# Dilated window attention: a second bank for weighted values, a third buffer of weights, output of two strips, and the turning moved behind the transposed scores

**Profiler page.** The page is one execution under the profiler, slowest core; times in us unless marked ns, Lnnn a source line. Parts: engine busy times, 40 slices in busy tenths (PEclk is TensorE's granted clock), DMA queues, the critical chain, the costliest instruction groups (busy, mean ns, idle before and its releaser), DMA issues.

```text
span 5028.1 us, 114078 instructions
## 1 busy us (share of the span) xinstructions
PE 4084.9 (81%) x35576; PEld 2460.1 (49%) x35576; DVE 3654.9 (73%) x7343; ACT 3097.6 (62%) x5980; POOL 2912.2 (58%) x3717
## 2 busy tenths in 40 slices
PE   2889888699488988779958998877985799886897
PEld 2366666344236665534424666653332466664343
DVE  4667766599677776569967776757996677665898
ACT  0478778455258877745535887864543588786454
POOL 1356668366336666746633666765662466685565
PEclk6999999899799999989979999999997999999998
DMA  4044433000114433300012443320001244332000
GB/s 157 13 91 94 92 84 78 36 25 25 57 26 96 91 90 85 86 22 25 25 48 46 92 92 92 82 79 12 25 25 48 60 93 92 89 82 66 21 25 22
DMA packets 474256, 313.22 MB, mean 62 GB/s; under 512 B 264932, under 2 KB 453344, under 8 KB 470240
## 3 DMA queue, kind: packets, MB, share of 16 engines
q1 hardware_dynamic: 473696, 306.31, 24.2%
HBM read 148.18 MB, written 74.60 MB: 44 GB/s over the span
## 4 chain that ended last, share of the span: by engine, by line
PE 47%; DVE 15%; issue 15%; ACT 14%; POOL 4%; SPq 2%; DMA 2%; DVEq 0%; ACTq 0%; POOLq 0%
PE bank L1013 7%; PE bank L1026 6%; PE bank L900 6%; PE bank L997 5%; PE bank L915 5%; DVE bank L1350 4%; PE bank L883 3%; ACT keys L1491 3%; DVE keys L1252 2%; ACT work L1454 2%; ACT work L1453 2%; POOL work L667 2%; ACT room L1460 2%; PE bank L830 2%; PE bank L811 2%
## 5 line engine op out<-in xcount | busy, mean ns | idle before, releaser
L667 POOL TENSOR_TENSOR work<-work 100x512 f16<-100x512 f32 x836 | 965.5, 1155 | 766.9 <-ACT work L1454 422.7
L1350 DVE SCALAR_TENSOR_TENSOR bank<-keys,dw_w,bank 128x512 f32<-128x512 f32 (+2 forms) x1696 | 1176.5, 704 | 99.5 <-PE bank L1013 45.7
L1230 DVE TENSOR_REDUCE mx<-bank 128x4 bf16<-128x400 f32 x836 | 479.9, 574 | 302.6 <-PE bank L856 287.9
L915 PE MATMUL bank<-n,qkv_w 128*128 128x512 f16 x2352 | 585.7, 387 | 71.7 <-DVE n L1217 40.1
L883 PE MATMUL bank<-work 100*128 100x65 f16 x10032 | 447.9, 194 | 227.2 <-DVE work L1240 157.4
L1013 PE MATMUL bank<-keys,room 128*128 128x512 f16 (+1 forms) x2304 | 544.0, 382 | 12.7 <-POOL keys L606 12.4
L883 PEld LDWEIGHTS bank<-work 100*128 100x128 f16 x10032 | 381.6, 97 | 343.5 <-issue 275.8
L1026 PE MATMUL bank<-room,keys 128*128 128x512 f16 (+2 forms) x1728 | 417.2, 383 | 158.7 <-POOL room L613 152.3
L1453 ACT ACTIVATE work<-bank 100x512 f16<-100x512 f32 x836 | 495.3, 593 | 28.2 <-PE bank L873 20.1
L1240 DVE TENSOR_TENSOR work<-bank,rec 64x128 f32<-64x128 f32 x1672 | 482.9, 289 | 40.4
L1460 ACT ACTIVATE room<-bank 4x512 f16<-4x512 bf16 x836 | 492.5, 589 | 20.2
(11 more groups left out here) (161 smaller groups left out, 7827.4 us busy)
## 6 DMA issues: line engine op xcount, KB each, us to landing
work<-vimg SPq DMA_DIRECT2D x836, 101.6 KB
vimg<-work SPq DMA_DIRECT2D x384, 130.0 KB, 2.6
room<-work SPq DMA_DIRECT2D x512, 64.0 KB, 2.0
room<-work SPq DMA_DIRECT2D x288, 72.0 KB, 2.1
g<-x_dram SPq DMA_DIRECT2D x8, 2048.0 KB, 10.0
room<-work SPq DMA_DIRECT2D x512, 32.0 KB, 2.0
room<-x_dram SPq DMA_DIRECT2D x56, 256.0 KB, 3.0
out_dram<-room SPq DMA_DIRECT2D x56, 256.0 KB, 2.1
```

The lines of the kernel that those rows point to most:

```text
L667: nc.gpsimd.tensor_tensor(ph[n % 2][:, 1], pb[n % 2], ph[n % 2][:, 0], ALU.subtract).then_inc(weights_low, 1)
L915: last = mm(to[:, :], qkv_w[:, s0, task.r - 1, k, col:col + P], n1[:, s1, k, y:y + (QB - 1) * r + 1:r, :], start=(m == 0), stop=(m == 5))
L1350: last = v.scalar_tensor_tensor(sums, win, dw_w[:, m, k:k + 1], sums, ALU.mult, ALU.add)
```

**Timings so far.**

| what | value |
|---|---|
| median of 3 runs | 5024.95 us (5024.91 to 5030.35) |
| the profiled execution's own time | 5029.95 us |
| its span in the profile | 5028.1 us |
| busy over the span: PE, PEld | 4084.9 us (81%), 2460.1 us (49%) |
| busy: DVE, ACT, POOL | 3654.9 us (73%), 3097.6 us (62%), 2912.2 us (58%) |
| mean granted TensorE clock | 0.93 |

**Reference program.**

```
n1 = layernorm(group_norm(x))                      # 4 x 256 channels x 64 x 64
for r in (1, 2, 3):                                # dilations
    q, k, v = split(conv1x1(n1, qkv_r))            # 8 heads of 32 channels
    s = einsum(q, unfold3(k, r)) * 32 ** -0.5      # 9 neighbours, distance r
    o = einsum(softmax(s over the 9), unfold3(v, r))
    t_r = x + o @ proj_r.T + proj_b_r
tr = relu(bn(conv1x1(cat(conv branch, t_1, t_2, t_3, pooled branch))))
out = x + tr + mlp(layernorm(tr))                  # 1x1, depthwise 3x3, 1x1
```

**Change tried.** The weighted values alternate between banks 6 and 7, and the turned quotient lies in the same bank behind them. The weights (`pb`, `ph`) have three buffers, the strip output (`attn`) two. The weighing moves from block n - 4 to n - 5 and the turning from n - 5 to n - 6 in a round; within the round the transposed scores now come first, then the turning, then the weighing. The weighing no longer waits for the division of the block before, but for the copy of the block two before. The two halves of a strip's projection stand in two rounds (blocks 6 and 7 of the next strip) in place of one (block 5). Four chunks of keys and values of the first dilation, not three, are made before the loop, and the others are due 5 blocks ahead, not 6.

```diff
-FIRST_CHUNKS = 3
-MADE_AHEAD = 6
+FIRST_CHUNKS = 4
+MADE_AHEAD = 5
-PROJECT_AT = 5
+PROJECT_AT = 6
-        taken |= {st.first, st.first + 1} | ({st.first + PROJECT_AT} if st.index else set())
+        taken |= {st.first, st.first + 1} | ({st.first + PROJECT_AT + t for t in range(CT)} if st.index else set())
-PROJECT_BY_BLOCK = {st.first + PROJECT_AT: st.index - 1 for st in STRIPS[1:]}
+PROJECT_BY_BLOCK = {st.first + PROJECT_AT + t: (st.index - 1, t) for st in STRIPS[1:] for t in range(CT)}
...
+        pv_out = [bank[6 + i][:, 0:PAIRS * 65] for i in range(2)]
+        turned = [bank[6 + i][:, 320:320 + P] for i in range(2)]
...
 def low_weights(b, n):                                  # POOL
-    pool.wait_ge(pv_ready, nth(b, max(n - 1, 0)))
+    pool.wait_ge(pv_ready, nth(b, max(n - 2, 0)))
-    nc.gpsimd.tensor_tensor(ph[n % 2][:, 1], pb[n % 2], ph[n % 2][:, 0], ALU.subtract)
+    nc.gpsimd.tensor_tensor(ph[n % 3][:, 1], pb[n % 3], ph[n % 3][:, 0], ALU.subtract)
...
 def weigh(b, n):                                        # PE
-    pe.wait_ge(norm_done, nth(b, n))
+    pe.wait_ge(at_copied, nth(b, max(n - 1, 0)))
-    last = mm(bank[6][:, j * 65:(j + 1) * 65], ph[n % 2][...], vb[n % NV][...])
+    last = mm(pv_out[n % 2][:, j * 65:(j + 1) * 65], ph[n % 3][...], vb[n % NV][...])
...
 def turn_out(b, n):                                     # PE
     pe.wait_ge(norm_done, nth(b, n + 1))
-    pe.wait_ge(at_copied, nth(b, n))
-    nc.tensor.transpose(bank[7][:, 0:P], an[:, n % 2]...)
+    nc.tensor.transpose(turned[n % 2], an[:, n % 2]...)
...
-for n in range(NB + 5):                                 # PE
+for n in range(NB + 6):
     ...
     if n in PROJECT_BY_BLOCK:
-        for t in range(CT):
-            make(b, FIND["p", 0, PROJECT_BY_BLOCK[n], t])
-    if 0 <= n - 4 < NB:
-        weigh(b, n - 4)
-    if 0 <= n - 5 < NB:
-        turn_out(b, n - 5)
+        make(b, FIND["p", 0, *PROJECT_BY_BLOCK[n]])
     if 0 <= n - 2 < NB:
         scores_t(b, BLOCKS[n - 2])
+    if 0 <= n - 6 < NB:
+        turn_out(b, n - 6)
+    if 0 <= n - 5 < NB:
+        weigh(b, n - 5)
...
                                                         # DVE
-        normalise(b, n - 4)
+        normalise(b, n - 5)
...
 def exps(b, n):                                         # ACT
-    act.wait_ge(pv_ready, nth(b, max(n - 1, 0)))
+    act.wait_ge(pv_ready, nth(b, max(n - 2, 0)))
...
 def copy_out(b, blk):                                   # ACT
-    if blk.turn == 0 and st_.index:
+    if blk.turn == 0 and st_.index > 1:
-            task = FIND["p", 0, st_.index - 1, t]
+            task = FIND["p", 0, st_.index - 2, t]
...
-nc = bacc.Bacc("TRN2", target_bir_lowering=False, num_devices=1)
+nc = bacc.Bacc("TRN2", target_bir_lowering=False, num_devices=1, dynamic_dma_scratch_size=2048)
```

More of the change, by code:

```diff
@@ L163 @@
 BEFORE_N = len(BEFORE)
-PROJECT_BY_BLOCK = {st.first + PROJECT_AT: st.index - 1 for st in STRIPS[1:]}
+PROJECT_BY_BLOCK = {st.first + PROJECT_AT + t: (st.index - 1, t) for st in STRIPS[1:] for t in range(CT)}
 for _n in range(NB):
     if _n in PROJECT_BY_BLOCK:
-        ALL += [Task("p", STRIPS[PROJECT_BY_BLOCK[_n]].r, PROJECT_BY_BLOCK[_n], t) for t in range(CT)]
+        ALL.append(Task("p", STRIPS[PROJECT_BY_BLOCK[_n][0]].r, *PROJECT_BY_BLOCK[_n]))
         BY_BLOCK.setdefault(_n, [])
@@ L265, in build @@
         room = sb("room", [P, 2 * 2 * PAIRS * NBMAX * 2 * NQ // 2])
-        work = sb("work", [P, NV * VROW + 2 * 2 * VROW + 2 * 512 + 2 * 512 + 2 * PAIRS * HD + 2 * CHUNK + 2 * NKB * PAIRS * NK // 2 + CT * NBMAX * NQ])
+        work = sb("work", [P, NV * VROW + 2 * 2 * VROW + 3 * 512 + 3 * 512 + 2 * PAIRS * HD + 2 * 2 * CHUNK + 2 * NKB * PAIRS * NK // 2 + CT * NBMAX * NQ])
         QW = PAIRS * NBMAX * 2 * NQ // 2
@@ L277, in build @@
         o += 2 * 2 * VROW
[L279 to L282, removed]
+        pb = [work[0:NK, o + i * 512:o + (i + 1) * 512] for i in range(3)]
+        o += 3 * 512
+        ph = [work[0:NK, o + i * 512:o + (i + 1) * 512].bitcast(F16).rearrange("p (s n) -> p s n", s=2) for i in range(3)]
+        o += 3 * 512
         an = work[:, o:o + 2 * PAIRS * HD].rearrange("p (i j c) -> p i j c", i=2, j=PAIRS)
         o += 2 * PAIRS * HD
-        attn = work[:, o:o + 2 * CHUNK].rearrange("p (a r w) -> p a r w", a=2, r=CH_ROWS)
-        o += 2 * CHUNK
+        attn = [work[:, o + i * 2 * CHUNK:o + (i + 1) * 2 * CHUNK].rearrange("p (a r w) -> p a r w", a=2, r=CH_ROWS) for i in range(2)]
+        o += 2 * 2 * CHUNK
         KBW = PAIRS * NK // 2
@@ L664, in low_weights @@
                 pool.wait_ge(exp_done, nth(b, n + 1))
-                pool.wait_ge(pv_ready, nth(b, max(n - 1, 0)))
+                pool.wait_ge(pv_ready, nth(b, max(n - 2, 0)))
                 pool.sem_inc(pool_passed, 1)
-                nc.gpsimd.tensor_tensor(ph[n % 2][:, 1], pb[n % 2], ph[n % 2][:, 0], ALU.subtract).then_inc(weights_low, 1)
+                nc.gpsimd.tensor_tensor(ph[n % 3][:, 1], pb[n % 3], ph[n % 3][:, 0], ALU.subtract).then_inc(weights_low, 1)
             KEYS_AHEAD = 5
@@ L879, in weigh @@
                 pe.wait_ge(vb_in[n % NV], b * (times * 16) + (n // NV + 1) * 16)
-                pe.wait_ge(norm_done, nth(b, n))
+                pe.wait_ge(at_copied, nth(b, max(n - 1, 0)))
                 for j in range(PAIRS):
                     for m, (s0, s1) in enumerate([(0, 0), (0, 1), (1, 0)]):
-                        last = mm(bank[6][:, j * 65:(j + 1) * 65], ph[n % 2][:, s0, j * P:(j + 1) * P], vb[n % NV][:, s1, j, :],
+                        last = mm(pv_out[n % 2][:, j * 65:(j + 1) * 65], ph[n % 3][:, s0, j * P:(j + 1) * P], vb[n % NV][:, s1, j, :],
                                   start=(m == 0), stop=(m == 2))
@@ L888, in turn_out @@
                 pe.wait_ge(norm_done, nth(b, n + 1))
-                pe.wait_ge(at_copied, nth(b, n))
-                nc.tensor.transpose(bank[7][:, 0:P], an[:, n % 2].rearrange("p j c -> p (j c)"), ident).then_inc(at_ready, 1)
+                nc.tensor.transpose(turned[n % 2], an[:, n % 2].rearrange("p j c -> p (j c)"), ident).then_inc(at_ready, 1)
             def make(b, task):
@@ L900, in make @@
                         last = mm(to[:, :], comp_w[:, task.r - 1, hp, task.part * P:(task.part + 1) * P],
-                                  attn[:, hp].rearrange("p r w -> p (r w)"), start=(hp == 0), stop=(hp == 1))
+                                  attn[task.at % 2][:, hp].rearrange("p r w -> p (r w)"), start=(hp == 0), stop=(hp == 1))
                 elif task.kind == "v":
@@ L1232, in normalise @@
             def normalise(b, n):
-                o_ = bank[6][:, 0:PAIRS * 65].rearrange("p (j c) -> p j c", j=PAIRS)
+                o_ = pv_out[n % 2].rearrange("p (j c) -> p j c", j=PAIRS)
                 dve.wait_ge(pv_ready, nth(b, n + 1))
@@ L1284, in attention @@
                     if n in PROJECT_BY_BLOCK:
-                        for t in range(CT):
-                            add(b, FIND["p", 0, PROJECT_BY_BLOCK[n], t])
-                    if 0 <= n - 4 < NB:
-                        normalise(b, n - 4)
+                        add(b, FIND["p", 0, *PROJECT_BY_BLOCK[n]])
+                    if 0 <= n - 5 < NB:
+                        normalise(b, n - 5)
                 for t in range(CT):
@@ L1451, in exps @@
                 act.wait_ge(st_ready, nth(b, n + 1))
-                act.wait_ge(pv_ready, nth(b, max(n - 1, 0)))
-                fn(ph[n % 2][:, 0], bank[4 + n % 2][0:NK, :], ACT.Exp, scale=HD ** -0.5)
-                fn(pb[n % 2], bank[4 + n % 2][0:NK, :], ACT.Exp, scale=HD ** -0.5).then_inc(exp_done, 1)
+                act.wait_ge(pv_ready, nth(b, max(n - 2, 0)))
+                fn(ph[n % 3][:, 0], bank[4 + n % 2][0:NK, :], ACT.Exp, scale=HD ** -0.5)
+                fn(pb[n % 3], bank[4 + n % 2][0:NK, :], ACT.Exp, scale=HD ** -0.5).then_inc(exp_done, 1)
             def copy_max(b, blk):
@@ L1467, in copy_out @@
                 act.wait_ge(at_ready, nth(b, n + 1))
-                if blk.turn == 0 and st_.index:
+                if blk.turn == 0 and st_.index > 1:
                     for t in range(CT):
-                        task = FIND["p", 0, st_.index - 1, t]
+                        task = FIND["p", 0, st_.index - 2, t]
                         act.wait_ge(made[task.index % 2], bank_count(b, task))
                 a = blk.col + blk.skip * st_.r
-                fn(attn[:, :, :, a:blk.col + (QB - 1) * st_.r + 1:st_.r],
-                   bank[7][:, 0:P].rearrange("p (e y x) -> p e y x", e=2, y=QB)[:, :, :, blk.skip:], ACT.Copy).then_inc(at_copied, 1)
+                fn(attn[st_.index % 2][:, :, :, a:blk.col + (QB - 1) * st_.r + 1:st_.r],
+                   turned[n % 2].rearrange("p (e y x) -> p e y x", e=2, y=QB)[:, :, :, blk.skip:], ACT.Copy).then_inc(at_copied, 1)
             def high_part(b, task):
@@ L1506, in attention @@
                     high_part(b, task)
-                for n in range(NB + 5):
+                for n in range(NB + 6):
```

(4 more changed lines are left out.)

**Outcome.** New time over old: 0.9602, so faster.

The kernel takes 4826.15 us (median of 4 runs, 4821.88 to 4827.14) against 5024.93 us for the kernel before on the same chip: a ratio of 0.9602, with a 95% interval of 0.9586 to 0.9619. 199 us, or 4.0%, are gone; 4900 us had been forecast. The profiled execution took 4825.77 us, with a span of 4823.9 us.

The account below looks back on a forecast made before the run. PE, less its waits, was taken to bound attention's first two dilations, with POOL close to it in the third. Gains of 72 and 68 us less 16 us of costs gave net 124 us: 4900 us, between 4830 and 4990.

Parts of the forecast that it names:

- That PE bounds the first two dilations, less its waits: Attention's first two dilations: PE is busy 91.41 of 100 us, no other engine above 81, so PE sets the time.
- the ceiling: PE's waits in attention, 64 us in a stretch of 188 blocks, 285 us over 836 blocks: the most that could come back.
- The third dilation: Strips of nine blocks there fall from 22.5 to 20.5 us: 2.0 us in each of 36 strips, 72 us.
- The first two dilations: In the other 128 blocks PE idles 34 us a batch; half comes back, 17 us, 68 over four batches.
- The two banks: Normalising no longer delays the weighing, but the turning still needs it: only waits shorter than the transposed scores' time go.
- The third buffer and the later weighing: In attention's pipeline, POOL gets a block of slack for its low weights; PE waited 17.6 us for them in 188 blocks.
- The split: Projection in two blocks, so POOL and ACT no longer stand still behind eight long matmuls; no separate size given.
- The costs: One more round to drain the pipeline and four tasks made before attention: about 4 us a batch, 16 in all.
- The way to the other side: Normalising's wait moves to the turning, squeezed tasks delay ACT and DVE, nothing comes back: 5055 us; chance of slower 0.12.

**Why the prediction missed.**

The main cause of the outcome: the projection of a finished strip, eight long f32 matmuls in the profile, no longer stands on end in one round but as four and four in two rounds (which takes a second strip output). At the old pace and with one bank this, with the larger buffers that go with it, turned 5030 us into 4874 us, 156 us; undone alone in the changed kernel it cost 82 us (4908 against 4826 us). The second cause is that the weighing no longer waits for the division of the block before. Beside the split, the second bank alone does that (4874 to 4817 us, 57 us) and the new pace and order alone do it too (4874 to 4828 us, 47 us); both together give 4826 us, so that whichever comes second adds nothing. The new plan of tasks gains nothing (5030 us).

The prediction said 4900 us, with a range from 4830 us; it was 4826 us. Point by point:

**That PE bounds the first two dilations, less its waits,** held: in the hundred us from 400 PE is now busy 96.09 us. But the sum of the waits, 285 us, was called the ceiling. It was not the whole of it: of the 204 us between the spans, 46 are busy time of PE, for the same 35,576 matmuls. The twelve matmuls of a weighing last 0.19 us each and take 0.53 us together, so they overlap while they follow each other; a wait may let them run out and start anew, and that would count as busy. This is not shown, and one run speaks against it as the whole account: with the new plan and the two banks PE waited less than with the plan alone, but was busy 19 us more (4093.8 against 4075.0 us). What the busy time follows is the split: it fell by 27 us with one bank (4075.0 to 4047.9), by 47 us with two at the old pace (4093.8 to 4047.2) and by 29 us in the changed kernel (4067.6 to 4039.0). Why stays open. The Trainium skill ("Perfetto Trace Analysis", Identifying the Most-Contended Engine) warns that matmul busy time is no good measure of how close a kernel is to its roofline, as pipelined instructions look smaller in the trace. By that, the trace agrees: the busy time shrank by 46 us with no work taken away.

**The third dilation** was forecast at 20.5 us a strip, down from 22.5; strips without other tasks take 20.7 us. The stage of the first batch fell by 10.2 us rather than 18: the new plan moves more making of keys and values into it (14 tasks, not 8), and six tasks of about 1.5 us fill that difference. The strip's size was right, and that POOL and PE end close together: POOL rose to 92.47 us busy in a hundred, PE to 87.04.

**The first two dilations are the step that failed.** The forecast was that PE idles 34 us in them in each batch and that half comes back, 68 us over four batches. Measured in the first batch, these stages fell from 408.7 to 355.7 us, 53 us. Ten tasks of about 1.5 us left them for the front and the third dilation, some 15 us; about 38 us remain, some 150 over four batches, where 68 were forecast. The term was short three times over. The stretch it was read from was quieter than the stage: over both dilations PE idled 48 us, not 34. Two thirds of it came back, not half: 31 us. And 22 us more came from busy time, of which the moved tasks are about two thirds. Most of the idle time came back by the split: with the new plan alone these stages still idled 48.7 us, with plan and split 25.3 us, in the changed kernel 17.1 us. Part of the stage's loss before was one event near its end: ACT waited 7.9 us for the store of values, PE 7.5 us behind it, and the granted clock of that dilation was 0.97; after, it is 1.00. With the new plan alone ACT's longest wait for that store is 2.5 us and the clock is 1.00, and PE's idle time in these stages is no smaller, so this is not where the missing time lies.

**The two banks** were said to take the division out of the weighing's way. True at the old order, 72 us without the split and 57 us with it; not in the kernel as changed, where putting one bank back cost under 2 us (4827.85 us), because the turning, now ahead of the weighing, waits for the same division. The prediction saw that the turning still needs it, and did not see that this makes the second bank redundant.

**The third buffer and the later weighing** were said to give POOL a block of slack. They do (against the kernel with the old pace and order, the weighing's wait for POOL goes from 49 us to none), and beside the second bank it is worth nothing: that kernel takes 4817 us. The slack is spent at the next wait, before the turning, and before the scores of a PE that now runs ahead of keys and queries.

**The split** was named for POOL and ACT, and had no price of its own beyond a share of the projection's wait for a free bank, 13.2 us in the stretch read. That wait was its largest single piece: two projections on end need both task banks at once, and with the new plan alone the second waited 48.8 us in 68 waits for DVE to free one. The rest of its 156 us, in the waits of other matmuls and in PE's busy time, was not in the sum.

**The costs**, 16 us, were less than half of what they came to: in the first batch the stretch from the first task to the first scores grew from 29.0 to 36.7 us, and the drain after the last scores from 16.0 to 17.3 us, 9 us a batch, or 36 over four. It offsets a part of the term that was too small above, by luck.

The way to the other side, in which the division's wait merely moves and nothing comes back, did not happen: the wait that moved to the turning is 73.6 us where 157.4 stood.

**What to carry to other kernels.**

In a loop like this, in which each engine runs its program in order, one long job on PE cost more than its own length: ACT stood still behind it for 3.48 us in one round, and it asked for two free banks at once. Try to cut it and put the pieces into different rounds before deepening the pipeline; here the cut was worth 82 to 156 us, the depth with its new order 47 us without a second bank and nothing with one. Of two changes that free the same wait (a second bank, another order), only one paid here: look which wait stands first in program order, and for the same semaphore. And price a stage by its whole extent in the profile, not by a hundred microseconds of it.

**What was not expected of the hardware.**

PE's busy time was not a constant of the work: over these kernels, with the same 35,576 matmuls, it went from 4093.8 us (new plan and two banks) down to 4039.0 us (the changed kernel). In the new order, alternating two banks between the weighing's writes and the readers, or keeping values and turned quotients each in one bank, made no difference (4826 and 4828 us).
